# All eight PSUM banks, O first and ScalarE norms for the last four tiles of a fused attention and ternary layer

**Profiler page.** How to read it: one execution, slowest core, us unless ns; L and a number is a source line. 1 busy time by engine, 2 the same in 40 slices (tenths; PEclk the granted TensorE clock), 3 DMA queues, 4 the chain that set the end, 5 groups by cost and what they waited for, 6 DMA issues and landing times.

```text
span 1004.9 us, 18880 instructions; the slowest of 8 cores (988.5 to 1004.9 us)
## 1 busy us (share of the span) xinstructions
PE 875.3 (87%) x5958; PEld 365.1 (36%) x6052; DVE 413.0 (41%) x861; ACT 614.5 (61%) x789; POOL 20.0 (2%) x41
## 2 busy tenths in 40 slices
PE   2699998387999999999999599699999999999574
PEld 1255455133443344334533233233333333333221
DVE  1214424174354434322444234344443553453665
ACT  0133333275777777777777378588878888887110
POOL 3000000000000000000000000000000000000000
PEclk9799999698999999999999799799999999999887
DMA  9995553643464235423333747313423404311211
GB/s 121 170 176 130 120 116 100 122 101 89 113 135 138 80 122 115 122 79 116 92 95 87 190 143 215 90 42 112 133 62 113 131 26 122 117 43 42 84 57 48
DMA packets 53810, 108.30 MB, mean 108 GB/s; under 512 B 7123, under 2 KB 37971, under 8 KB 50260
## 3 DMA queue, kind: packets, MB, share of 16 engines
q1 hardware_dynamic: 48388, 88.11, 30.1%
q0 software_dynamic: 5328, 18.98, 12.4%
HBM read 96.67 MB, written 29.36 MB: 125 GB/s over the span
## 4 chain that ended last, share of the span: by engine, by line
PE 73%; DMA 9%; issue 5%; DVE 5%; ACT 5%; SPq 2%; POOL 0%; DVEq 0%; ACTq 0%; another core or an unknown queue 0%; POOLq 0%
PE pSC L413 14%; PE pAV L436 13%; PE pFl L373 10%; PE pSM L441 10%; PE pFl L369 8%; PE pFl L381 6%; PE pFl L394 6%; PE pFl L385 5%; DMA w_v<-wvT 4%; ACT exp_b L512 4%; DMA q_run<-q_scr 2%; DMA w_sti<-ternT 2%; PE pFl L398 1%; SPq L273 1%; DMA q_scr<-krot 1%
## 5 line engine op out<-in xcount | busy, mean ns | idle before, releaser
L512 ACT ACTIVATE exp_b<-pSC 128x1024 bf16<-128x1024 f32 (+2 forms) x576 | 516.6, 949 | 193.9 <-PE pSC L413 193.6
L436 PE MATMUL pAV<-exp_b,v_run 128*64 128x512 bf16 (+7 forms) x1280 | 222.4, 356 | 26.0 <-DVE exp_b L666 12.2
L441 PE MATMUL pSM<-exp_b,ones_v 128*64 128x512 bf16 (+7 forms) x1280 | 213.6, 346 | 0.0
L413 PE MATMUL pSC<-q_run,k_run 64*128 64x512 bf16 (+7 forms) x1280 | 180.5, 347 | 34.7 <-DMA q_run<-q_scr 26.5
L369 PE MATMUL pFl<-x_T,w_k 128*128 128x512 bf16 x483 | 120.1, 387 | 18.4 <-DMA x_T<-x_kvT 12.3
L373 PE MATMUL pFl<-w_v,x_T 128*128 128x512 bf16 x488 | 123.4, 393 | 10.7 <-DMA w_v<-wvT 7.5
L436 PEld LDWEIGHTS pAV<-exp_b,v_run 128*64 128x64 bf16 x1280 | 74.0, 109 | 129.1 <-issue 100.8
L413 PEld LDWEIGHTS pSC<-q_run,k_run 64*128 64x128 bf16 x1280 | 57.2, 94 | 171.4 <-issue 166.5
L394 PE MATMUL pFl<-w_fT,xqT 128*128 128x512 bf16 x235 | 70.5, 411 | 15.1 <-DVE xqT L601 6.8
L441 PEld LDWEIGHTS pSM<-exp_b,ones_v 128*64 128x64 bf16 x1280 | 73.0, 111 | 24.4 <-issue 0.9
L369 PEld LDWEIGHTS pFl<-x_T,w_k 128*128 128x128 bf16 x512 | 45.3, 99 | 83.1 <-issue 39.5
(11 more groups left out here) (52 smaller groups left out, 429.5 us busy)
## 6 DMA issues: line engine op xcount, KB each, us to landing
x_T<-x_kvT POOLq DMA_DIRECT2D x8, 1024.0 KB, 11.0
k_scr<-krot SPq DMA_DIRECT2D x32, 256.0 KB, 2.3
v_scr<-v_stg SPq DMA_DIRECT2D x8, 1024.0 KB, 5.2
y<-x_own SPq DMA_DIRECT2D x16, 512.0 KB, 4.8
k_run<-k_scr SPq DMA_DIRECT2D x32, 256.0 KB, 4.1
v_run<-v_scr SPq DMA_DIRECT2D x8, 1024.0 KB, 6.9
out<-y SPq DMA_DIRECT2D x16, 512.0 KB, 2.9
k_run<-k_scr SPq DMA_DIRECT2D x32, 192.0 KB, 3.3
```

What stands on the lines that cost most here:

```text
L413: mm = te.matmul(pSC[u % 2][:, e * 512 + off:e * 512 + off + nc_], k_run[bi][r, t * 128:(t + 1) * 128], q_run[bi][r, c0:512], start=True, ...
L436: te.matmul(pAV[hh * 64:(hh + 1) * 64, c0:512], v_run[bi][:, t * 128 + hh * 64:t * 128 + (hh + 1) * 64], exp_b[u % 4][:, hh * 512 + off:hh ...
L441: mm = te.matmul(pSM[hh * 64:(hh + 1) * 64, c0:512], ones_v[:], exp_b[u % 4][:, hh * 512 + off:hh * 512 + off + nc_], tile_position=(0, hh ...
L512: sc.activation(exp_b[u % 4][:].rearrange("p (e c) -> p e c", e=2)[:, :, 0:w], pSC[u % 2][:].rearrange("p (e c) -> p e c", e=2)[:, :, 0:w] ...
```

**Starting point.**

| what | value |
|---|---|
| median of 3 runs (lowest, highest) | 1007.59 us (1004.12, 1032.6) |
| profiled execution: its own time / span of its slowest core | 1006.42 / 1004.9 us |
| spans of the eight cores | 988.5 to 1004.9 us |
| busy: TensorE, ScalarE, VectorE | 875.3 (87%), 614.5 (61%), 413.0 (41%) us |
| last attention matmul, by the timeline | 930.9 us |
| F of tile 11 begins / ends on TensorE | 936.2 / 941.5 us |
| granted clock, 940 to 950 us / 950 to 960 / 980 to 990 / 990 to 1005 | 1.00 / 0.66 / 0.99 / 0.61 |
| TensorE busy in the same stretches | 8.63 / 4.85 / 5.67 / 6.42 us |
| VectorE busy in the same stretches | 8.53 / 6.63 / 7.68 / 4.72 us |

**Reference program.**

```python
# x: (4, 4096, 1024), 16 heads of 64
qkv = einsum('bsi,oi->bso', x, W_qkv);  Q, K, V = split(qkv, 3)      # by heads; rope on Q and K
scores = where(causal, Q @ K.T / sqrt(64), -inf)
att = (softmax(scores) @ V) @ W_o.T
x = layernorm(x + att)
x_dq = clip(round(x / scale), -127, 127) * scale                       # scale = max(act_scale, 1e-5)
x = layernorm(x + x_dq @ (ternary_weight - 1).T + bias)
```

**Change tried.** The last four tiles get a new order of pieces (O of all four first), a bank each out of all eight (those of attention's `pSC`, `pAV` and `pSM` too), and a new division of work: ScalarE applies the first norm of tiles 12 to 15, the second of tiles 12 to 14, and the last step of the quantising. The residual tiles are six, loaded four tiles ahead.

```diff
+NY = 6
-PIECES += _ff(11) + _o(12) + _o(13) + _t(12) + _ff(12) + _t(13)
-for _g in range(14, NT):
-    PIECES += _o(_g) + _ff(_g - 1) + _t(_g)
-PIECES += _ff(NT - 1)
+PIECES += _ff(11) + _o(12) + _o(13) + _o(14) + _o(15) + _t(12) + _t(13) + _ff(12) + _t(14) + _ff(13)
+PIECES += _t(15) + _ff(14) + _ff(15)
+TAIL = NOVER + 2
+BANK = [p % 2 if p < TAIL else (2 + p - TAIL) % 8 for p in range(len(PIECES))]
+BEFORE = [max((r for r in range(p) if BANK[r] == BANK[p]), default=None) for p in range(len(PIECES))]
+TAILN = [(g, 0) for g in range(12, NT)] + [(g, 1) for g in range(12, NT - 1)]
...
+        banks = [pFl[0], pFl[1], half(pSC[0], 0), half(pSC[0], 1), half(pSC[1], 0), half(pSC[1], 1), pAV, pSM]
...
 # SyncE
-                if kind == "F" and h == 0 and 4 <= g + 2 < NT:
-                    xo_load(g + 2)
+                if kind == "F" and h == 0 and NY <= g + 4 < NT:
+                    xo_load(g + 4)
 # TensorE
-                if p >= 2:
-                    wait_taken(te, p - 2)
+                if BEFORE[p] is not None:
+                    wait_taken(te, BEFORE[p])
 # ScalarE
+            def tail_norm(g, k):
+                sc.wait_ge(s_rstd[k], g + 1)
+                sc.activation(col(g, k, 2), col(g, k, 0), ACTF.Identity, scale=col(g, k, 3)).then_inc(s_nb, 1)
+                sc.wait_ge(s_nb, 2 * TAILN.index((g, k)) + 1)
+                sc.activation(col(g, k, 2), col(g, k, 2), ACTF.Identity, scale=-1.0).then_inc(s_nb, 1)
+                sc.wait_ge(s_nb, 2 * TAILN.index((g, k)) + 2)
+                sc.activation(y[g % NY][:], y[g % NY][:], ACTF.Identity, scale=col(g, k, 3),
+                              bias=col(g, k, 2)).then_inc(s_yo if k else s_yln, 1)
+            def tail_quant(g):
+                sc.wait_ge(s_pc, PIDX[("T", g - 2, 0, 0)] + 1)
+                sc.wait_ge(s_up, g + 1)
+                sc.activation(xq[g % 2][:], uf[g % 2][:], ACTF.Identity, bias=rndb[:, 0:1]).then_inc(s_xq, 1)
...
-            for p in range(NOVER, len(PIECES)):
-                if ON_ACT[p]:
-                    take(p)
-                rstd_after(p)
+            rstd_after(PIDX[("F", 11, 1, 0)])
+            for g in range(12, NT):
+                rstd_after(PIDX[("O", g, 1, 0)])
+                tail_norm(g, 0)
+                if g >= 14:
+                    take(PIDX[("T", g - 2, 0, 0)])
+                if g >= 13:
+                    tail_quant(g - 1)
+            tail_quant(NT - 1)
+            for g in range(12, NT):
+                if g + 2 < NT:
+                    take(PIDX[("T", g + 2, 0, 0)])
+                rstd_after(PIDX[("F", g, 1, 0)])
+                if g < NT - 1:
+                    tail_norm(g, 1)
 # VectorE: quant(g)
+                if g >= 14:
+                    v.wait_ge(s_xq, g - 1)
...
-                v.tensor_scalar(xq[g % 2][:], uf[g % 2][:], -RND, None, op0=ALU.add).then_inc(s_xq, 1)
+                if g < 12:
...
+                    v.tensor_scalar(xq[g % 2][:], uf[g % 2][:], -RND, None, op0=ALU.add).then_inc(s_xq, 1)
 # VectorE: the last loop
                 if not ON_ACT[p]:
                     take(p)
                     stats(p)
-                norm_after(p - 1)
-            norm_after(len(PIECES) - 1)
+                if PIECES[p - 1][1] < 12:
+                    norm_after(p - 1)
+                if PIECES[p - 2][0] == "O" and PIECES[p - 2][1] >= 12 and PIECES[p - 2][2] == 1:
+                    quant(PIECES[p - 2][1])
+            norm(NT - 1, 1)
```

More of the change, by code:

```diff
@@ L123, in build_nc @@
         epsb = sb("epsb", [128, 1], F32)
+        rndb = sb("rndb", [128, 1], F32)
         maskb = sb("maskb", [128, 256], BF16)
@@ L154, in build_nc @@
         w_fT = sb("w_fT", [128, 8 * 1024], BF16)
-        y = [sb(f"y{i}", [128, 1024], F32) for i in range(4)]
+        y = [sb(f"y{i}", [128, 1024], F32) for i in range(NY)]
         uf = [sb(f"uf{i}", [128, 1024], F32) for i in range(2)]
@@ L170, in build_nc @@
         s_cp, s_ln, s_rec, s_an = sem("s_cp"), sem("s_ln"), sem("s_rec"), sem("s_an")
-        s_xo = sems("s_xo", 4)
+        s_xo = sems("s_xo", NY)
         s_bn, s_mv, s_l, s_rstd = sems("s_bn", 2), sems("s_mv", 2), sems("s_l", 2), sems("s_rstd", 2)
-        s_yln, s_uf, s_up, s_xq, s_yo = sem("s_yln"), sem("s_uf"), sem("s_up"), sem("s_xq"), sem("s_yo")
-        s_out = sems("s_out", 4)
+        s_nb, s_yln, s_uf, s_up, s_xq, s_yo = sem("s_nb"), sem("s_yln"), sem("s_uf"), sem("s_up"), sem("s_xq"), sem("s_yo")
+        s_out = sems("s_out", NY)
         block = es.enter_context(nc.Block())
@@ L182, in build_nc, with bank_of @@
         half = lambda b, h: b[:, h * 512:(h + 1) * 512]
+        banks = [pFl[0], pFl[1], half(pSC[0], 0), half(pSC[0], 1), half(pSC[1], 0), half(pSC[1], 1), pAV, pSM]
+        def bank_of(p):
+            return banks[BANK[p]][:, :]
         def wait_taken(e, p):
@@ L287, in xo_load @@
             def xo_load(g):
-                if g >= 4:
-                    sy.wait_ge(s_out[g % 4], 16 * (g // 4))
+                if g >= NY:
+                    sy.wait_ge(s_out[g % NY], 16 * (g // NY))
                 else:
@@ L294, in xo_load @@
                         sy.wait_ge(s_kst[b], 16 * 32)
-                sy.dma_start(out=y[g % 4][:], in_=x_own[g * 128:(g + 1) * 128, :]).then_inc(s_xo[g % 4], 16)
+                sy.dma_start(out=y[g % NY][:], in_=x_own[g * 128:(g + 1) * 128, :]).then_inc(s_xo[g % NY], 16)
             def out_store(g):
                 sy.wait_ge(s_yo, g + 1)
-                sy.dma_start(out=out[g * 128:(g + 1) * 128, :], in_=y[g % 4][:]).then_inc(s_out[g % 4], 16)
+                sy.dma_start(out=out[g * 128:(g + 1) * 128, :], in_=y[g % NY][:]).then_inc(s_out[g % NY], 16)
             def out_moves(p):
@@ L318, in sp_prog @@
                         if p == 159:
-                            for g in range(4):
+                            for g in range(NY):
                                 xo_load(g)
@@ L331, in sp_prog @@
             out_store(NT - 1)
-            for b in range(4):
-                sy.wait_ge(s_out[b], 16 * 4)
+            for b in range(NY):
+                sy.wait_ge(s_out[b], 16 * len(range(b, NT, NY)))
         def pe_prog(te):
@@ L364, in item @@
                 kind, i, q, e = PIECES[p]
-                bank = pFl[p % 2]
+                bank = bank_of(p)
                 if k == 0:
@@ L368, in item @@
                 if kind == "K":
-                    mm = te.matmul(bank[:, :], w_k[q][:, k * 256 + e * 128:k * 256 + (e + 1) * 128],
+                    mm = te.matmul(bank, w_k[q][:, k * 256 + e * 128:k * 256 + (e + 1) * 128],
                                    x_T[i % 2][:, k * 512:(k + 1) * 512],
@@ L372, in item @@
                 elif kind == "V":
-                    mm = te.matmul(bank[:, :], x_T[i % 2][:, k * 512 + q * 128:k * 512 + (q + 1) * 128],
+                    mm = te.matmul(bank, x_T[i % 2][:, k * 512 + q * 128:k * 512 + (q + 1) * 128],
                                    w_v[e][:, k * 512:(k + 1) * 512],
@@ L384, in item @@
                 elif kind == "O":
-                    mm = te.matmul(bank[:, :], attn_n[:, k * 2048 + i * 128:k * 2048 + (i + 1) * 128],
+                    mm = te.matmul(bank, attn_n[:, k * 2048 + i * 128:k * 2048 + (i + 1) * 128],
                                    w_oT[:, k * 1024 + q * 512:k * 1024 + (q + 1) * 512],
@@ L388, in item @@
                 elif kind == "T":
-                    tb = bank[:].bitcast(BF16)
+                    tb = bank.bitcast(BF16)
                     for c in range(4 * k, 4 * k + 4):
@@ L393, in item @@
                 elif k < 8:
-                    mm = te.matmul(bank[:, :], xqT[i % 2][:, k * 128:(k + 1) * 128],
+                    mm = te.matmul(bank, xqT[i % 2][:, k * 128:(k + 1) * 128],
                                    w_fT[:, k * 1024 + q * 512:k * 1024 + (q + 1) * 512],
@@ L397, in item @@
                 else:
-                    mm = te.matmul(bank[:, :], onesb[0:1, :], biasb[0:1, q * 512:(q + 1) * 512],
+                    mm = te.matmul(bank, onesb[0:1, :], biasb[0:1, q * 512:(q + 1) * 512],
                                    start=False, stop=True, skip_group_check=True)
@@ L447, in pe_prog @@
                 item(m)
-            te.wait_ge(s_cons, 6)
+            te.wait_ge(s_cons, 7)
             for s in range(NSTEP):
@@ L471, in take @@
                         sc.wait_ge(s_rs, n - 3)
-                    sc.copy(half(kraw[n % 4], e), bank[:, :]).then_inc(s_evA, 1)
+                    sc.copy(half(kraw[n % 4], e), bank).then_inc(s_evA, 1)
                 elif kind == "V":
@@ L477, in take @@
                         :, e * 4:(e + 1) * 4, q, :]
-                    sc.copy(dst, bank[:, :].rearrange("p (j c) -> p j c", j=4)).then_inc(s_evA, 1)
+                    sc.copy(dst, bank.rearrange("p (j c) -> p j c", j=4)).then_inc(s_evA, 1)
                 else:
                     wait_free(i)
-                    sc.copy(xqT[i % 2][:], bank[:].bitcast(BF16)).then_inc(s_evA, 1)
```

(33 more changed lines are left out.)

**Effect.** Run time went down by 1.7%.

The kernel after takes 989.2 us (median of 5 runs, lowest 988.1); before, on the same chip, 1004.12 us (median of 5). The ratio is 0.9833, with a 95% interval of 0.9808 to 0.9858: 1.7% faster, and not by 2%. It is taken from the fast runs alone, without one slow run of each kernel (1032.6 us before, 1012.83 us after). The two medians by themselves give 0.985. The profiled execution took 989.2 us, its slowest core (core 2) 987.6 us.

What follows compares the result with a forecast made beforehand. Bound behind attention: a chain of hand-overs, no engine. O to 956 us, tile 13's transposes near 961, 2 us lower clock, 18.4 us of F and transposes: last matmul 982 instead of 998.3, 6.6 us unchanged; about 16 us less, 991 us (984 to 999).

Steps and rivals of the forecast that it cites:

- chain of hand-overs: Behind attention, tiles pass between TensorE, VectorE and ScalarE; TensorE waits 9.5 us for quantised tiles, 6.1 us for evicted transposes.
- O of four tiles ends: On TensorE, after F of tile 11 at about 941.5 us: twice 7.12 us, to 956 us.
- T of tile 13 begins: The transposes of tile 13, ahead of F of tile 12, were to begin near 961 us, after ScalarE's rounding.
- TensorE's stop before it: TensorE was to idle about 5 us before the transposes of tile 13, which was quantised on VectorE near 958 us.
- lower clock behind the stop: After idling for tile 13, TensorE was to pay some 2 us more for matmuls at a lower clock.
- last matmul ends: TensorE's final F piece was to end near 982 us instead of 998.3 us, after 18.4 us of F and transposes.
- from there to the end: The 6.6 us after TensorE's final matmul were to stay, as tile 15's last norm remains on VectorE.
- VectorE was put at 5.2 us for a tile: Per tile, two adds, two statistics, one aggregation and two quantising steps on VectorE: some 5.2 us with gaps.
- ScalarE's norm and rounding: In the last tiles ScalarE was to run norm, eviction and rounding in order, at about 1.0 us each.
- The way to end slower: ScalarE's new operations cost several times a microsecond, for instance by table reloads, holding back transposes and F: about 1012 us; slower 0.03.

**Why the prediction was right.**

The forecast was about 16 us less behind attention, and so 991 us from 1007.59 us. Measured were 16.4 us less in the stretch behind attention, and 14.9 us between the medians of the whole kernel (1004.12 to 989.2 us).

**What bounds the tail.** It was said that a chain of hand-overs and no engine bounds the part behind attention. That held, and it is the main cause of the outcome: the order of the pieces. In the old order O of a tile stands right ahead of the one F that can cover its way through add, statistics, norm, quantising, transposing and eviction, and TensorE stood still for 17.6 us in four tiles. With O of all four tiles first, the way of one tile is covered by the O and F of the others, and TensorE stood still for 4.5 us. The new order alone, with two banks and all work on VectorE, shortened the stretch behind attention from 73.2 to 64.3 us, 8.9 of 16.4 us (six residual tiles, which it needs, included). The other two parts without it left the stretch at 74.0 us and the time at 1.0003 of before (0.9984 to 1.0022).

**What the other parts are worth.** The prediction gave no split, and needed one to be more than a right sum. Behind the new order eight banks take off 2.6 us (with ScalarE's share) or 3.3 us (without), and ScalarE's share 4.3 us (with eight banks) or 4.9 us (with two). With eight banks, what ScalarE's share gains is not an earlier tile 13: TensorE's stop ahead of its transposes was 4.4 us with all work on VectorE and 4.3 us with ScalarE's share. Most of it comes at the end: with ScalarE's share VectorE took out the last piece 0.1 us after TensorE had done it, without it 3.3 us after. In the old order the banks, with six residual tiles, took off 1.0 us, and ScalarE's share on top of them added 1.8 us. There TensorE waited 3.1 us longer for quantised tiles and 2.9 us less for evicted transposes, 15.8 against 15.6 us in all, and ran more matmuls at the lower clock. As the two kernels also differ in the order of ScalarE's list, it is not shown that ScalarE's share as such costs time there, only that it did not help. What the six residual tiles bring by themselves was not tried.

**The terms of the sum.** Counted from the end of attention on the slowest core:

| term | predicted | measured |
|---|---|---|
| O of four tiles ends | 25.1 us | 24.6 us |
| T of tile 13 begins | 30 us | 29.4 us |
| TensorE's stop before it | 5 us | 4.3 us |
| lower clock behind the stop | 2 us | 2.0 us, what is left of 40.05 us after waits and work at the full clock |
| last matmul ends | 51 us | 50.7 us |
| from there to the end | 6.6 us | 6.7 us |

Two durations were off in opposite directions, and that the terms came out so close owes something to luck. VectorE was put at 5.2 us for a tile while it takes out O and quantises; from tile 14's first add to tile 15's it took 4.5 us (951.36 to 955.90 us), since gaps were counted generously. So it was done with its part of tile 13 25.8 us behind attention, and not 27.1 us. ScalarE's norm and rounding were put at 1.0 us each, by the time of the eviction of T; they took 1.24 and 1.14 us, against 0.99 us for the eviction, so that the three took 3.5 us instead of 3. The Trainium skill has part of this difference ("ScalarE: Activation LUTs", section "What ACT_TABLE_LOAD costs"): each operand of one value per partition, as a scale or a bias, adds about 93 ns to an activation. This trace agrees for the second such operand: the rounding has one and took 1.14 us, the norm has two and took 1.24 us. The eviction has none, but reads another memory and another type, so its 0.99 us tell less.

**The way to end slower.** It was a reload of ScalarE's function tables between Exp and Identity, held to be unlikely. It did not occur: Ln, Exp and the two small Identity operations of a tile's norm began at 954.63, 955.01, 955.31 and 955.98 us, 0.3 to 0.7 us apart, and the full-size norm took 1.24 us. The Trainium skill agrees ("ScalarE: Activation LUTs", section "Table sets: the hidden batching unit"): identity is in every set, and one set holds both Exp and Ln.

**The clock.** The stop and the matmuls behind it were priced together, 5 and 2 us, and this was right on the slowest core (4.3 and 2.0 us). After 4.3 us of standing still TensorE ran at half its clock: five matmuls in 2.34 us, about 0.47 us each, where eight in 1.90 us come later; the granted clock is 0.50 over 959.6 to 964.5 us and 1.00 over 970 to 981 us, and the two levels are 1.2 and 2.4 GHz. On five other cores the same stop cost only about 1 us in this way. In the kernel before there were several such stops, and the lower clock cost 5.6 us in all on the slowest core (3.1 to 6.6 us over the cores); between the slowest cores 3.6 us of the gain are put down to it, beside 13.1 us of waits.

**What to carry to other kernels.**

Where one engine's idle time is put down to a chain of hand-overs, first change the order so that independent tiles cover the chain; here more banks and a second engine for the same chain brought nothing before that (73.2 and 74.0 us). Afterwards TensorE waited for banks and VectorE had a queue at the end, and then both paid (64.3 to 56.8 us). Measure a change to the end of a kernel from the last instruction that it does not touch: cores differed by 10 us and more in when attention ended, but by 1 to 2 us in the stretch behind it.

**What the runs showed of the hardware.**

That the parts do not add up from one order to the other was more than expected: eight banks and ScalarE's share together gave 7.5 us in the new order (64.3 to 56.8 us) and nothing in the old one (73.2 and 74.0 us, with ranges over the cores that overlap). The same stop of 4.3 us did not cost the same on all cores: what the lower clock behind it took was 0.7 to 1.0 us on five of them and 1.9 to 2.2 us on three. A stop split up cost no less here than one in a piece: with two banks the stop ahead of tile 13 was 2.4 us instead of 4.3 us, the bank waits ahead of it took 1.8 us, and on the slowest core the matmuls behind it still ran five in 2.34 us; over the cores what is left after waits and work was 1.5 to 2.9 us, against 0.7 to 2.2 us.
